# Reordering the two groups behind the recurrent stage of a fused four-layer graph kernel

## The chip, the cores and the metric

The kernel runs on all 8 cores of one Trainium2 chip, each with an eighth of the batch (8 of 64 items). The metric is the device time in microseconds (us) of the slowest core, median of several runs. Engines are named as in the profile: PE (TensorE matmuls), PEld (its weight loads), DVE (VectorE), ACT (ScalarE), POOL (GpSimd), SP (the engine that issues DMAs).

## The reference

Four layers follow one another, each added to its input and normalised over the last axis of 128:

```python
x = _layernorm(x + L0(x))            # attention over 256 edges, softmax by source node
x = _layernorm(x + L1(x, adj))       # two graph convolutions with relu, then LSTM sweeps of length 1, 2, 3, 4
x = _layernorm(x + L2(x, adj))       # h = relu(x@w1_loop + adj@(x@w1_neigh) + b1), again with w2; (x + h) * 0.5
x = _layernorm(x + L3(x, adj))       # scores = q @ k.T / sqrt(128) + adj under a causal mask; softmax; @ v @ Wo
```

x is 64 x 128 nodes x 128 channels in f32, and adj is 128 x 128. The sweeps of L1 are the recurrent stage. In L3 the kernel uses two weight products: (Wq Wk^T), by which one projection of x gives what is multiplied with x itself to the scores, and (Wv Wo), by which one projection gives values that already hold the output weights. They are called the attention weight product below.

## The kernel before

A core's 8 items form two groups, 0 and 1, of four items each. A group's tile is 128 x 512 (4 items of 128 nodes or channels side by side). Each group owns four of the eight PSUM banks, `bank(g, 0)` to `bank(g, 3)`. Every operation on a group on PE is either one product with 512 columns (two passes in f32, shown as x2) or four with 128 columns (shown as x8; a transpose of f32 is one pass, so x4). Nothing is scheduled by a program: each engine has its instructions in the order in which the code writes them, and semaphores (`S[...]`) tie the engines together. So an instruction that waits holds up all that stands behind it on its engine.

The layernorm of L0 (`layernorms`, L1007 for the scaling): DVE takes the moments of both groups, POOL raises the variance to the power of -0.5, and DVE scales the eight 128 x 128 tiles one by one, each with its own semaphore count. PE meanwhile runs nine products on a constant tile (`keep_warm(KEEP_WARM, ...)`, L386) and two row products (L511), and then takes the scaled tiles one by one (L374).

The recurrent stage (L539 on PE, L750 and L770 on ACT, L1025 to L1041 on DVE) alternates the groups. At its end PE computes the attention weight product (L585, L586) into bank(1, 3), ACT copies it into `w3T` (L791), and PE waits for the last hidden state of group 1 (`with_h(1)`, L561).

Behind it, for each group g, in this data order (the semaphore is what the next step waits for):

- DVE scales x2 (`new_x2`); PE transposes it (`turn_and_spread`, L380) and multiplies it with the adjacency (L374, `ax2_mm`); ACT copies x2T; DVE copies ax2 (L1082) and ACT makes `x2_three` (L802).
- `conv1` (L599, L601), then ACT `relu_h1` (an evacuation at L795 into h1T); `conv2_neighbours` (L374), ACT `keep_n2` (L795), `conv2_loop` (L374) and `conv2_spread` (L613, `conv_mm`).
- DVE `add_conv` (L1088) and `conv_moments` (L986, L989); ACT `root_of(2, g)` (L826), a square root that needs ACT's Sqrt table; DVE `new_x3` (L999, L1007), which counts x3_ok tile by tile.
- PE `turn` (L380 on x3), a copy to x3T, `attention_queries` (L625), a copy to q3, `attention_scores` (L630, onto the mask that `mask_under_scores` laid there at L617), `attention_values` (L374), a copy to v3.
- DVE `row_maxima` (L1097); ACT `exponentials` (L820), which needs the Exp table; DVE `probabilities` (L1109); PE `turn_probabilities` (L380); a copy to pT; PE `attend` (L650) onto x3 that `x3_under_result` laid there (L640); DVE moments, ACT `root_of(3, g)` with the Sqrt table again, DVE `shift_for_result`, and the scaling on ACT (`result`, L836) and, for half of group 1, on DVE (L1137); then the DMA out.

`load_table` (L831) is a dummy activation of one element that has ACT's table changed ahead of need. It stands three times: Sqrt behind `keep_n2(1)`, Exp behind `root_of(2, 1)`, Sqrt behind `keep_pT(0)`. The orders of the three engines stand at the end of their blocks, as lists of calls.

Of the kernel before, what the change touches and what calls it, by code (L numbers as in the profile page):

```python
# [33 lines left out]
KEEP_WARM = 9  # L34
# [10 lines left out]
def build(nc, B, E, HEADS, SKIPS, xt, xn, idx, w_q, early, late, lstm_w, lbias, row_bias, const, out):  # L45
# [18 lines left out]
    with ctx:  # L64
# [137 lines left out]
        def bank(g, k):  # L202
            return ps[:, 4 * g + k, :]
# [162 lines left out]
        def _(pe):  # L366
# [141 lines left out]
            keep_warm(KEEP_WARM, bank(1, 2))  # L508
# [6 lines left out]
            for g in range(G):  # L515
                project(bank(g, 2), x1[:, g, :], adjT, ready="x1_ok", g=g).then_inc(S["ax1_mm"], 1)
                mm(bank(g, 1), rb_rows[:, 1, :], per_group_row(rs_plain[:]), start=True, stop=False,
                   skip_group_check=True)
# [65 lines left out]
            pe.wait_ge(S["s_late"], 16)  # L584
            mm(bank(1, 3)[:, 0:P], wqT, wkT, start=True, stop=True)  # L585
            mm(bank(1, 3)[:, P:2 * P], wvT, wo, start=True, stop=True).then_inc(S["w3_mm"], 1)  # L586


            def turn_and_spread(g):
                if g == 1:  # L590
                    pe.wait_ge(S["w3_ok"], 1)
                mm(bank(g, 3), one_rows[:], per_group_row(rb_rows[:, 2, :]), start=True, stop=False,
                   skip_group_check=True)
                transposes(bank(g, 1), x2[:, g, :], "x2_ok", g).then_inc(S["x2T_mm"], 1)
                project(bank(g, 0), x2[:, g, :], adjT).then_inc(S["ax2_mm"], 1)
# [50 lines left out]
            def attend(g):  # L646
# [5 lines left out]
                m.then_inc(S["zz_mm"], 1)  # L652
# [3 lines left out]
            turn_and_spread(0)  # L656
            conv1(0)
            turn_and_spread(1)
            conv2_neighbours(0)
            conv1(1)  # L660
            conv2_loop(0)
            conv2_neighbours(1)
            conv2_spread(0)
            conv2_loop(1)
            conv2_spread(1)
            mask_under_scores(0)
            mask_under_scores(1)
            keep_warm(2, bank(1, 0))
            turn(0)
            attention_queries(0)  # L670
            turn(1)
            attention_scores(0)
            attention_queries(1)
            attention_values(0)
            attention_scores(1)
            attention_values(1)
            x3_under_result(0, 0, GRP)
            turn_probabilities(0)
            x3_under_result(1, 0, GRP // 2)
            attend(0)  # L680
            turn_probabilities(1)
            x3_under_result(1, GRP // 2, GRP // 2)
# [4 lines left out]
        def _(act):  # L687
# [51 lines left out]
            evacuate(y_s, 0, "y_mm", "y_ok")  # L739
            evacuate(ax1, 2, "ax1_mm", "ax1_ok")  # L740
# [49 lines left out]
            act.wait_ge(S["w3_mm"], 1)  # L790
            copy(w3T[:].rearrange("p k n -> p (k n)"), bank(1, 3)[:, 0:2 * P]).then_inc(S["w3_ok"], 1)  # L791

# [48 lines left out]

            keep_x2T(0)
# [3 lines left out]
            keep_n2(0)  # L846
            three_x2(1)
            relu_h1(1)
            keep_n2(1)
# [382 lines left out]
```

## Time and profile before

| what | value |
|---|---|
| device time, three runs | 128.8 us median (128.54 to 129.34) |
| device time of the profiled execution | 128.96 us |
| its span, slowest core (core 6) | 127.0 us |
| spans of the eight cores | 122.5 to 127.0 us |
| granted TensorE clock, mean of a core | 0.979 to 0.997 |
| from the start of `with_h(1)` to the end of the span | 91.88 to 127.0 us |

The span runs from the first to the last instruction of the core; the device time holds about 2 us more. All times in the rows are us from the start of the span of core 6, unless marked ns.

### The profile page before, as it was taken

Reading aid. Unit: us, or ns where it says so; the run is one execution under the profiler, and the core shown is the slowest. Engines: PE = TensorE matmul, PEld = TensorE weight load, DVE = VectorE, ACT = ScalarE, POOL = GpSimd, SP = SyncE. Lnnn points to the kernel's source line nnn. Section 1 sums busy time; section 2 is a strip of 40 time slices with the busy share of each in tenths; the row PEclk is TensorE's granted clock in tenths of the full one; section 3 lists DMA queues with packets and bytes.
Section 4 is the critical chain, followed back from the end, with each engine's and each line's share of the span. In section 5 each row is a group of like instructions: output and inputs, shape, how many; then the busy total and the mean of one; then the engine's idle time right before and its main releaser. Section 6 shows DMA issues by size and latency. Waiting matters only on the chain.

```text
span 127.0 us, 1816 instructions; the slowest of 8 cores (122.5 to 127.0 us)
## 1 busy us (share of the span) xinstructions
PE 112.2 (88%) x643; PEld 86.3 (68%) x645; DVE 71.8 (57%) x240; ACT 67.0 (53%) x176; POOL 14.8 (12%) x39
## 2 busy tenths in 40 slices
PE   5659999999999997999989997989799999799820
PEld 1158956449869775877979897978586684278620
DVE  1814457889892015437366546455894229768761
ACT  4044560601105679595776776685534561835871
POOL 6942000000060003122000000000311000000000
PEclk9999999999999999999999999999999999999998
DMA  2899940000000000000000000000000000000004
GB/s 67 99 351 330 299 201 6 0 0 3 0 0 0 0 5 3 0 0 0 0 0 5 0 0 0 0 0 5 0 0 0 3 0 0 0 5 0 0 6 159
DMA packets 2312, 4.91 MB, mean 39 GB/s; under 512 B 512, under 2 KB 896, under 8 KB 2304
## 3 DMA queue, kind: packets, MB, share of 16 engines
q1 hardware_dynamic: 2016, 4.48, 11.6%
q10 hardware_dynamic: 288, 0.33, 1.1%
q8 instruction: 5, 0.08, 0.3%
q14 instruction: 3, 0.02, 0.1%
HBM read 4.28 MB, written 0.52 MB: 38 GB/s over the span
## 4 chain that ended last, share of the span: by engine, by line
PE 66%; DVE 13%; ACT 11%; DMA 5%; issue 2%; SPq 0%; ACTq 0%
PE ps L539 21%; PE ps L374 11%; DMA xT<-xt 5%; ACT gate_t L750 5%; PE ps L472 3%; PE ps L395 3%; PE ps L447 3%; PE ps L501 3%; DVE stats L986 3%; ACT tanh_c L770 2%; PE ps L650 2%; PE ps L630 2%; DVE uw L1028 2%; PE ps L561 2%; PE ps L420 2%
## 5 line engine op out<-in xcount | busy, mean ns | idle before, releaser
L750 ACT ACTIVATE gate_t<-ps,gate_bias 128x128 f32<-128x128 f32 (+2 forms) x78 | 26.7, 410 | 7.5 <-PE ps L539 7.3
L539 PE MATMUL ps<-hid,lw 128*128 128x128 f32 (+2 forms) x96 | 15.2, 306 | 0.5 <-DVE hid L1041 0.5
L539 PEld LDWEIGHTS ps<-hid,lw 128*128 128x128 f32 x96 | 13.5, 191 | 1.4 <-DVE hid L1041 0.9
L539 PE MATMUL ps<-h_all,lw 128*128 128x256 f32 x52 | 12.3, 389 | 0.8 <-DVE h_all L1041 0.7
L539 PEld LDWEIGHTS ps<-h_all,lw 128*128 128x128 f32 x52 | 9.6, 189 | 3.8 <-DVE h_all L1041 1.6
L343 POOL TENSOR_TENSOR rstd<-var_eps,mhalf 128x4 f32<-128x4 f32 x4 | 4.2, 1042 | 60.4 <-DVE var_eps L994 60.4
L770 ACT ACTIVATE tanh_c<-gate_t 128x256 f32<-128x256 f32 (+2 forms) x22 | 7.7, 357 | 6.1 <-DVE gate_t L1031 5.0
L1025 DVE SCALAR_TENSOR_TENSOR gate_t<-gate_t 128x256 f32<-128x256 f32 (+2 forms) x10 | 3.9, 393 | 11.7 <-ACT gate_t L750 11.7
L1028 DVE SCALAR_TENSOR_TENSOR uw<-gate_t 128x256 f32<-128x256 f32 (+2 forms) x12 | 6.0, 496 | 5.5 <-ACT gate_t L750 5.5
L539 PE MATMUL ps<-h_quads,lw 128*128 128x128 f32 x60 | 7.9, 278 | 0.8 <-DVE h_quads L1041 0.7
L539 PEld LDWEIGHTS ps<-h_quads,lw 128*128 128x128 f32 x60 | 7.2, 192 | 1.3 <-DVE h_quads L1041 1.3
L539 PE MATMUL ps<-h_thirds,lw 128*128 128x168 f32 x44 | 7.3, 313 | 0.6 <-DVE h_thirds L1041 0.6
L1041 DVE SCALAR_TENSOR_TENSOR hid<-gate_t,tanh_c 128x128 f32<-128x128 f32 (+2 forms) x12 | 3.9, 329 | 6.3 <-ACT tanh_c L770 6.3
L539 PEld LDWEIGHTS ps<-h_thirds,lw 128*128 128x128 f32 x44 | 6.6, 188 | 1.2 <-issue 1.2
L386 PE MATMUL ps<-warm 128*128 128x512 bf16 x17 | 5.9, 498 | 1.6 <-DVE warm L878 1.5
L986 DVE BATCH_NORM_STATS2 stats<-ps 128x6 f32<-128x128 f32 x24 | 5.3, 285 | 1.8 <-PE ps L650 0.9
L395 PE MATMUL ps<-wq,xT 128*128 128x128 f32 x16 | 4.0, 429 | 2.6 <-DMA xT<-xt 2.6
L395 PEld LDWEIGHTS ps<-wq,xT 128*128 128x128 f32 x16 | 3.6, 330 | 3.6 <-issue 3.5
L1007 DVE TENSOR_SCALAR x<-ps,moments,rstd 128x128 f32<-128x128 f32 x16 | 5.4, 406 | 0.4 <-POOL rstd L343 0.4
L386 PEld LDWEIGHTS ps<-warm 128*128 128x128 bf16 x19 | 2.1, 117 | 4.6 <-issue 2.2
L737 ACT ACTIVATE y_s<-ps 128x512 f32<-128x512 f32 x2 | 1.2, 598 | 6.9 <-PE ps L501 6.9
L374 PE MATMUL ps<-we,x 128*128 128x128 f32 x32 | 4.8, 292 | 0.0
(194 smaller groups left out, 212.4 us busy)
## 6 DMA issues: line engine op xcount, KB each, us to landing
lw<-lstm_w SPq DMA_DIRECT2D x3, 512.0 KB, 12.3
wl<-late SPq DMA_DIRECT2D x1, 704.5 KB, 9.8
xT<-xt SPq DMA_DIRECT2D x2, 256.0 KB, 6.7
x<-xn SPq DMA_DIRECT2D x1, 512.0 KB, 11.8
out<-o_s SPq DMA_DIRECT2D x2, 256.0 KB, 2.1
we<-early ACTq DMA_DIRECT2D x1, 256.5 KB, 6.7
lw<-lstm_w SPq DMA_DIRECT2D x1, 256.0 KB, 6.8
rb<-row_bias SPq DMA_DIRECT2D x1, 192.0 KB, 6.7
```

What stands on the lines that cost most here:

```text
L343: nc.gpsimd.tensor_tensor(rstd[:, j, g, :], var_eps[:, j, g, :], mhalf[:], ALU.pow).then_inc(S["rstd_ok"], 1)
L374: m = mm(tile(dst, b), tile(src_s, b), w, start=start, stop=True, skip_group_check=not start)
L386: mm(at, warm[:, 0:P], warm[:], start=True, stop=True)
L395: m = mm(tile(bank(g, 0), b), xT[:, g * GRP + b, :], wq[:], start=True, stop=True)
L539: m = mm(gate_at(k, g, q), lw[:, mat, q, :], h, start=opens and q == gates[0], stop=True, skip_group_check=True)
L750: return activation(gate_t[:, g, k % 2, q, 0:w], gate_at(k, g, q), ACT.Tanh, scale=0.5 if p == 1 else 0.25, bias=gate_bias[:, p - 1, q:q + 1])
L770: activation(tanh_c[:, g, k % 2, 0:w], gate_t[:, g, (k + 1) % 2, SLOT_S, 0:w], ACT.Tanh, scale=0.5).then_inc(S["l_tanh"], 1)
L986: m = v.bn_stats(stats[:, j, g, b, :], src(b))
L1007: v.tensor_scalar(tile(dst, b), src(b), moments[:, j, g, b, 0:1], rstd[:, j, g, b:b + 1], ALU.subtract, ALU.mult).then_inc(S[ok], 1)
L1025: v.scalar_tensor_tensor(out=cell, in0=now[:, SLOT_I, 0:w], scalar=1.0, in1=now[:, SLOT_G, 0:w], op0=ALU.add, op1=ALU.mult).then_inc(S["l_ ...
L1028: done(v.scalar_tensor_tensor(out=uw[:, g, :, 0:w], in0=now[:, SLOT_F:SLOT_I + 1:2, 0:w], scalar=1.0, in1=now[:, SLOT_G:SLOT_S + 1, 0:w][: ...
L1041: return v.scalar_tensor_tensor(out=out, in0=one, scalar=1.0, in1=other, op0=ALU.add, op1=ALU.mult)
```

## The change

On PE: KEEP_WARM falls from 9 to 6, and the attention weight product moves from the end of the recurrent stage into the gap of the first layernorm, ahead of these products, with its wait for the late weights (`s_late`); the warm products now write bank(0, 2). PE waits for `w3_ok` before the first product on group 1 there. ACT copies `w3T` between the evacuations of y_s and of ax1. Behind the recurrent stage the calls on PE, ACT and DVE are written in another order, in which group 0 comes first. Four evacuations change engine: ax2 of group 1, v3 of group 1 and x3T of group 1 go from DVE to ACT, pT of group 0 from ACT to DVE. The two warm products ahead of the attention are gone. `attend` signals after two items and after four, and DVE starts the moments of group 1's result at the first of the two signals.

```diff
-KEEP_WARM = 9
+KEEP_WARM = 6
...
-            keep_warm(KEEP_WARM, bank(1, 2))
+            pe.wait_ge(S["s_late"], 16)
+            mm(bank(1, 2)[:, 0:P], wqT, wkT, start=True, stop=True)
+            mm(bank(1, 2)[:, P:2 * P], wvT, wo, start=True, stop=True).then_inc(S["w3_mm"], 1)
+            keep_warm(KEEP_WARM, bank(0, 2))
...
             with_h(1)
-            turn_and_spread(0)
+            turn_x2(0)
+            spread_x2(0)
             conv1(0)
-            turn_and_spread(1)
+            turn_x2(1)
             conv2_neighbours(0)
+            conv2_loop(0)
+            conv2_spread(0)
+            spread_x2(1)
             conv1(1)
-            conv2_loop(0)
+            mask_under_scores(0)
             conv2_neighbours(1)
-            conv2_spread(0)
+            turn(0)
             conv2_loop(1)
             conv2_spread(1)
...
# ACT
             keep_n2(0)
+            keep_ax2(1)
             three_x2(1)
+            load_table(ACT.Sqrt)
             relu_h1(1)
+            root_of(2, 0)
             keep_n2(1)
-            load_table(ACT.Sqrt)
-            root_of(2, 0)
             keep_x3T(0)
+            keep_queries(0)
             root_of(2, 1)
             load_table(ACT.Exp)
-            keep_queries(0)
+            keep_x3T(1)
             exponentials(0)
+            keep_attention_values(1)
             exponentials(1)
-            keep_pT(0)
             load_table(ACT.Sqrt)
             keep_pT(1)
...
# DVE
             new_x2(1)
-            keep_ax2(1)
             add_conv(0)
             conv_moments(0)
+            new_x3(0)
             add_conv(1)
-            new_x3(0)
             conv_moments(1)
             new_x3(1)
-            keep_x3T(1)
             row_maxima(0)
+            keep_attention_values(0)
             keep_queries(1)
-            keep_attention_values(0)
+            probabilities(0)
             row_maxima(1)
-            probabilities(0)
-            keep_attention_values(1)
+            keep_pT(0)
             probabilities(1)
...
             def moments_of_result(g):
-                moments_when(3, g, lambda b: result_tile(g, b), "zz_mm")
+
+                dve.wait_ge(S["zz_mm"], 2 * g + 1 if g == G - 1 else 2 * g + 2)
+                for b in range(GRP):
+                    if g == G - 1 and b == GRP // 2:
+                        dve.wait_ge(S["zz_mm"], 2 * G)
+                    m = v.bn_stats(stats[:, 3, g, b, :], result_tile(g, b))
```

What stands in a row on PE in the convolution stage, in the kernel before, from the product of group 1's x2 with the adjacency to the end of the stage (h1T with `wl` is `conv2_neighbours` or `conv2_loop`, four products each, n2 with `we` is `conv2_spread`):

```order
L374 MATMUL ps<-we,x2_49 128x128 x4
L374 MATMUL ps<-wl,h1T_52 128x128 [waits h1T_ok]
L374 MATMUL ps<-wl,h1T_52 128x128 x3
L599 MATMUL ps<-x2T_50,wl 128x512 [waits x2T_ok]
L601 MATMUL ps<-ax2_51,wl 128x512 [waits ax2_ok]
L374 MATMUL ps<-wl,h1T_52 128x128 x4
L374 MATMUL ps<-wl,h1T_52 128x128 [waits h1T_ok]
L374 MATMUL ps<-wl,h1T_52 128x128 x3
L613 MATMUL ps<-n2_53,we 128x512 [waits n2_ok]
L374 MATMUL ps<-wl,h1T_52 128x128 x4
L613 MATMUL ps<-n2_53,we 128x512 [waits n2_ok]
```

And in the changed kernel, from `conv2_neighbours(0)` on:

```order
L374 MATMUL ps<-wl,h1T_52 128x128 [waits h1T_ok]
L374 MATMUL ps<-wl,h1T_52 128x128 x7
L613 MATMUL ps<-n2_53,we 128x512 [waits n2_ok]
L374 MATMUL ps<-we,x2_49 128x128 x4
L599 MATMUL ps<-x2T_50,wl 128x512 [waits x2T_ok]
L601 MATMUL ps<-ax2_51,wl 128x512 [waits ax2_ok]
L617 MATMUL ps<-mask,ident 128x512
L374 MATMUL ps<-wl,h1T_52 128x128 [waits h1T_ok]
L374 MATMUL ps<-wl,h1T_52 128x128 x3
L380 MATMUL ps<-ident,x3_56 128x128 [waits x3_ok] x4
L374 MATMUL ps<-wl,h1T_52 128x128 x4
L613 MATMUL ps<-n2_53,we 128x512 [waits n2_ok]
```

Group 0's second convolution now stands ahead of group 1's product with the adjacency and its first convolution; one mask product and the transposes of group 0's x3 stand in the middle of group 1's second convolution.

ACT at the same place, in the kernel before, from the copy of group 0's n2:

```order
L795 ACTIVATE n2_53<-ps 128x512 [waits n2_mm]
L802 ACTIVATE x2_three_54<-x2_49 128x512 [waits x2_ok]
L795 ACTIVATE h1T_52<-ps,wl 128x512 [waits h1T_mm]
L795 ACTIVATE n2_53<-ps 128x512 [waits n2_mm]
L831 ACT_TABLE_LOAD
L831 ACTIVATE table_in<-ones 128x1
L826 ACTIVATE root<-moments,ln_eps 128x4 [waits mv_ok]
L795 ACTIVATE x3T_57<-ps 128x512 [waits x3T_mm]
L826 ACTIVATE root<-moments,ln_eps 128x4 [waits mv_ok]
```

And in the changed kernel, from the same copy:

```order
L796 ACTIVATE n2_53<-ps 128x512 [waits n2_mm]
L796 ACTIVATE ax2_51<-ps 128x512 [waits ax2_mm]
L803 ACTIVATE x2_three_54<-x2_49 128x512 [waits x2_ok]
L832 ACT_TABLE_LOAD
L832 ACTIVATE table_in<-ones 128x1
L796 ACTIVATE h1T_52<-ps,wl 128x512 [waits h1T_mm]
L827 ACTIVATE root<-moments,ln_eps 128x4 [waits mv_ok]
L796 ACTIVATE n2_53<-ps 128x512 [waits n2_mm]
L796 ACTIVATE x3T_57<-ps 128x512 [waits x3T_mm]
L796 ACTIVATE q3_58<-ps 128x512 [waits q3_mm]
```

The copy of ax2 of group 1 is new here, and the first table load now stands ahead of the h1T copy of group 1 instead of behind the last n2 copy; the second square root now stands behind the copy of group 0's queries.

PE at the head of the attention stage, in the kernel before, from `attention_queries(0)`:

```order
L625 MATMUL ps<-x3T_57,w3T 128x512 [waits x3T_ok]
L380 MATMUL ps<-ident,x3_56 128x128 [waits x3_ok] x4
L630 MATMUL ps<-x3T_57,q3_58 128x128 [waits q3_ok]
L630 MATMUL ps<-x3T_57,q3_58 128x128 x3
L625 MATMUL ps<-x3T_57,w3T 128x512 [waits x3T_ok]
L374 MATMUL ps<-w3T,x3T_57 128x128 x4
L630 MATMUL ps<-x3T_57,q3_58 128x128 [waits q3_ok]
```

And in the changed kernel:

```order
L625 MATMUL ps<-x3T_57,w3T 128x512 [waits x3T_ok]
L374 MATMUL ps<-w3T,x3T_57 128x128 x4
L630 MATMUL ps<-x3T_57,q3_58 128x128 [waits q3_ok]
L630 MATMUL ps<-x3T_57,q3_58 128x128 x3
L640 MATMUL ps<-x3_56,ident 128x512
L617 MATMUL ps<-mask,ident 128x512
L380 MATMUL ps<-ident,x3_56 128x128 [waits x3_ok] x4
L625 MATMUL ps<-x3T_57,w3T 128x512 [waits x3T_ok]
L374 MATMUL ps<-w3T,x3T_57 128x128 x4
```

Group 0's values, scores and x3 under its result, and group 1's mask, now stand ahead of the transposes of group 1's x3.

## Rows read from the trace of the kernel before

**Rows 1.** The page's part on engines: busy time, share of the span, instructions.
```profile
PE 112.2 (88%) x643; PEld 86.3 (68%) x645; DVE 71.8 (57%) x240; ACT 67.0 (53%) x176; POOL 14.8 (12%) x39
```

**Rows 2.** Windows: the two stretches behind the recurrent stage; us, busy by engine, PEclk, DMA share, GB/s.
```profile
91.90:107.50 15.60, 15.55 (x84) 10.77 (x85) 8.96 (x34) 6.59 (x11) 1.01 (x1) 1.00 0.00 1
107.50:124.00 16.50, 12.49 (x75) 8.90 (x73) 12.29 (x52) 11.03 (x33) 0.00 (x0) 1.00 0.02 8
```

**Rows 3.** Timeline, first layernorm's gap: start, us, engine, line, operation, [idle before <-releaser].
```profile
34.23 1.89 PE L386 MATMUL ps<-warm 128*128 128x512 bf16 x8
...
35.77 0.82 PE L511 MATMUL ps<-rb_rows,rs_rows 128*128 128x512 f32 x2
...
36.09 2.64 DVE L1007 TENSOR_SCALAR x<-ps,moments,rstd 128x128 f32<-128x128 f32 x8
...
36.55 1.45 PE L374 MATMUL ps<-we,x 128*128 128x128 f32 x8
...
38.03 0.60 ACT L737 ACTIVATE ax<-ps 128x512 f32<-128x512 f32 x1 [5.07 <-PE ps L374]
```

**Rows 4.** Timeline, end of the recurrent stage.
```profile
90.55 0.39 PE L585 MATMUL ps<-wl 128*128 128x128 f32 x2
...
91.41 0.35 ACT L791 COPY w3T<-ps 128x256 f32<-128x256 f32 x1
...
91.88 1.16 PE L561 MATMUL ps<-half_ident,h_quads 128*128 128x128 f32 x8 [0.72 <-DVE h_quads L1041]
```

**Rows 5.** Chain of waits, convolution stage to queries: start, us, engine, written tile, line.
```profile
97.46 1.79 PE ps L374 x16
99.24 0.86 PE ps L599 x2
...
103.80 0.70 DVE u_s L1088
...
104.53 0.89 DVE stats L986 x4
...
108.44 0.39 DVE moments L989 x4
...
108.85 0.30 ACT root L826
...
109.17 1.28 ACT L831
...
110.67 0.50 ACT q L795
```

**Rows 6.** Chain of waits, group 1's maxima to its last square root.
```profile
115.20 0.70 DVE nmax L1097
...
115.93 1.51 ACT p L820 x8
...
119.20 0.45 PE ps L380 x4
...
119.68 0.61 ACT pT L795
...
120.33 1.17 PE ps L650 x8
...
121.52 0.90 DVE stats L986 x4
...
122.86 0.31 ACT root L826
```

**Rows 7.** Timeline, four groups of instructions on ACT and DVE behind the recurrent stage.
```profile
101.00 0.69 ACT L795 ACTIVATE h1T<-ps,wl 128x512 f32<-128x512 f32 x1 [0.60 <-PE ps L601]
...
109.40 1.12 DVE L1007 TENSOR_SCALAR x<-u_s,moments,rstd 128x128 f32<-128x128 f32 x4
...
117.69 0.88 DVE L1109 TENSOR_SCALAR p<-p,rinv 128x128 f32<-128x128 f32 x4
...
121.32 1.51 ACT L836 ACTIVATE o_s<-ps,shift,rstd 128x128 f32<-128x128 f32 x4 [0.44 <-DVE shift L1132]
```

More of the change, by code:

```diff
@@ L515, in _ @@
             for g in range(G):
+                if g == 1:
+                    pe.wait_ge(S["w3_ok"], 1)
                 project(bank(g, 2), x1[:, g, :], adjT, ready="x1_ok", g=g).then_inc(S["ax1_mm"], 1)
@@ L581, in _, with turn_x2 @@
             residual(1)
[L584 to L591, printed above, removed]
+            def turn_x2(g):
                 mm(bank(g, 3), one_rows[:], per_group_row(rb_rows[:, 2, :]), start=True, stop=False,
@@ L594, in turn_and_spread, with spread_x2 @@
                 transposes(bank(g, 1), x2[:, g, :], "x2_ok", g).then_inc(S["x2T_mm"], 1)
+            def spread_x2(g):
                 project(bank(g, 0), x2[:, g, :], adjT).then_inc(S["ax2_mm"], 1)
@@ L739, in _ @@
             evacuate(y_s, 0, "y_mm", "y_ok")
+            act.wait_ge(S["w3_mm"], 1)
+            copy(w3T[:].rearrange("p k n -> p (k n)"), bank(1, 2)[:, 0:2 * P]).then_inc(S["w3_ok"], 1)
             evacuate(ax1, 2, "ax1_mm", "ax1_ok")
@@ L788, in _ @@
                         other_gates(*u)
-            act.wait_ge(S["w3_mm"], 1)
-            copy(w3T[:].rearrange("p k n -> p (k n)"), bank(1, 3)[:, 0:2 * P]).then_inc(S["w3_ok"], 1)
             def evacuate_one(g, dst, k, ready, ok, func=ACT.Copy, **kw):
@@ L840, in keep_pT, with keep_ax2, keep_attention_values @@
                 evacuate_one(g, pT, 0, "pT_mm", "pT_ok")
+            def keep_ax2(g):
+                evacuate_one(g, ax2, 0, "ax2_mm", "ax2_ok")
+            def keep_attention_values(g):
+                evacuate_one(g, v3, 3, "v3_mm", "v3_ok")
             keep_x2T(0)
@@ L1124, in keep_queries, with keep_pT @@
                 v.tensor_scalar(q3[:, g, :], bank(g, 1), SCALE, None, ALU.mult).then_inc(S["q3_ok"], 1)
+            def keep_pT(g):
+                dve.wait_ge(S["pT_mm"], g + 1)
+                v.tensor_copy(pT[:, g, :], bank(g, 0)).then_inc(S["pT_ok"], 1)
             def moments_of_result(g):
-                moments_when(3, g, lambda b: result_tile(g, b), "zz_mm")
+                dve.wait_ge(S["zz_mm"], 2 * g + 1 if g == G - 1 else 2 * g + 2)
[3 more added lines that the diff above has]
+                    m = v.bn_stats(stats[:, 3, g, b, :], result_tile(g, b))
+                done(m)
+                for b in range(GRP):
+                    m = v.bn_aggr(moments[:, 3, g, b, :], stats[:, 3, g, b, :])
+                m.then_inc(S["mv_ok"], 1)
             def shift_for_result(g):
```

20 lines of the change are left out of this document (9 added, 11 removed).

## The prediction

> **What bounds the kernel now.** I read the page's part on engines first [rows 1]: PE is busy for 112.2 of 127.0 us, DVE for 71.8 and ACT for 67.0. So PE is the engine to watch, but a share over the whole span says nothing of a stretch. The windows behind the recurrent stage say more [rows 2]. From 91.9 to 107.5 PE is busy for 15.55 of 15.60 us: there its own work is the bound, and an order can't make it shorter. From 107.5 to 124.0 it is busy for 12.49 of 16.50 us, and its last product ends at 120.33 + 1.17 = 121.50 [rows 6], so of 14.0 us it idles 1.5. There the bound is a ring of short waits, each engine for the other. The granted clock is 1.00 in both windows, the level of 2.4 GHz. Last I followed the chain of waits through these stretches [rows 5, 6]: PE to the last convolution, then DVE and ACT by turns, and at the end group 1's maxima, exponentials, transposes, `attend`, moments, root. What ends last is group 1's attention. That is what the change must bring forward, and it is the group that the change puts second.
>
> **The first layernorm's gap.** Before, nine warm products (eight shown, 1.89 us, so 0.21 each) and two row products lead up to 36.59 (35.77 + 0.82) [rows 3]. After, the weight product (two products of 128 columns at 0.22, an eighth of 1.79 [rows 5]) takes 0.44 and six warm products 1.26, together 1.70 instead of 1.89. PE is there 0.2 us earlier, and gains nothing: DVE starts to scale at 36.09, one tile per 0.33 us (2.64 for eight), so the first tile is there at about 36.5, when PE now starts (36.55) [rows 3], and the last at 38.7 whatever PE does. Both ends: a gain of at most 0.2 us, and a loss of at most 0.44 if three fewer warm products did not make room. ACT's copy of the product (0.35 [rows 4]) falls in the 5.07 us that ACT idles ahead of ax1 [rows 3] and meets nobody. I take 0.
>
> **The end of the recurrent stage.** The weight product and its copy go from here. PE idles 0.72 us behind them, waiting for the last hidden state, and ACT's copy ends at 91.76 with nothing to do until the x2 transposes [rows 4]. What is late next is the same hidden state at 91.88. I take 0, and no reason allows a gain or a loss over 0.1.
>
> **The convolution stage, step by step.** Up to the transposes of group 1's x2 PE's order is unchanged; in the chain it is through with them at 97.46. The costs that I use: four products of 128 columns 0.89 (1.79 for two such sets), one product of 512 columns 0.86, transposes 0.45, an evacuation on ACT 0.6, on DVE 0.7, and 0.05 to 0.1 us for PE to start after a wait [rows 5 to 7].
>
> - After, PE does `conv2_neighbours(0)` and `conv2_loop(0)` (98.35, 99.24) and `conv2_spread(0)` to 100.10. DVE's `add_conv(0)` starts at about 100.1 instead of 103.80 [rows 5]. This is the lead, 3.7 us.
> - `spread_x2(1)` to 101.0; ACT copies ax2 to 101.6 while PE does the first product of `conv1(1)`; the second ends at 102.7. Before, it ended at 100.96, since ACT's h1T copy starts at 101.00 [rows 7]. Group 1 is 1.75 us late.
> - ACT, behind its ax2 copy: `three_x2(1)` to 102.2, then the table load. A load takes 1.28 us, and the next real activation starts 1.50 us after the load did (109.17 to 110.67 [rows 5]). So the h1T copy of group 1 starts at 103.6 instead of 102.75. PE fills 0.86 of the wait with the mask product and idles 0.75 us. Before, the load stood ahead of nothing but group 0's root, whose moments aren't there before 105.8 (104.53 + 0.89 + 0.39 [rows 5]). This is the price of the new place: 0.85 us on group 1's path.
> - h1T is there at 104.3. `conv2_neighbours(1)` ends at 105.3. Group 0's moments were ready at 102.2, but its root is queued behind that load and that copy: 104.3 to 104.6, then reciprocal and tiles of 0.28 to 105.95 (0.55 from root to first tile, 1.12 for four [rows 5, 7]). The transposes wait for them, a further 0.3 us, to 106.1. `conv2_loop(1)` 107.0, `conv2_spread(1)` 107.85. Before, group 1's spread ended 0.89 + 0.86 behind group 0's, which `add_conv(0)` puts at about 103.65 [rows 5], so at 105.4: group 1's convolution is 2.5 us late.
>
> **The attention stage.** PE goes on without a gap: queries 0 to 108.7, values 0 to 109.6, scores 0 to 110.55, x3 under the result to 111.4, mask 1 to 112.25. DVE has meanwhile added group 1's convolution at 108.0, taken the moments to 109.9 (0.70, 0.89, 0.39), had the root at 110.4 and scaled all tiles by 111.7 [rows 5, 7]. Before, they were there at 110.5. So of the 2.5 us DVE has won back 1.3, because it no longer interleaves the two groups, and PE adds 0.5 by taking the transposes only at 112.25. They end at 112.7; ACT copies x3T to 113.5; queries 1 to 114.5; values 1 to 115.4; DVE's query copy to 115.3; scores 1 to 116.5; maxima 0.70; the exponentials start at 117.3, against 115.93 before [rows 6]. Group 1 is now 1.35 us late.
>
> Here it wins back a part. Before, group 0's pT copy stood on ACT behind group 1's exponentials, and `attend(0)` stood on PE ahead of group 1's transposes [rows 6]: group 1's probabilities were ready (117.69 + 0.88 = 118.57 [rows 7]) while the transposes ran at 119.2. After, DVE has scaled group 0's probabilities by 116.4 and taken group 1's maxima by 117.3 when PE has transposed the former (117.4), and copies pT of group 0 at once (117.5 to 118.15); `attend(0)` runs 118.2 to 119.35, and the transposes wait for nothing but their tiles. Exponentials end at 118.8, reciprocal and four tiles (0.22 + 0.88) at 119.9, transposes at 120.25, pT copy at 120.9, `attend(1)` from 121.0 instead of 120.33. That is 0.7 late. Taking the moments in halves saves the first two tiles' 0.45 us only as far as DVE is free, which it is not before 121.9; they end at 123.2. The last root, queued behind ACT's four tiles of group 0 (1.51 us [rows 7]; from 121.95), starts at 123.4 instead of 122.86. Everything behind it is unchanged.
>
> **The sum.** 0 + 0 + 0.55, rounded to +0.6 for the small start-ups. On the profiled execution of 128.96 us (span 127.0 and 2 us around it) that gives 129.5; it lies 0.16 above the median of 128.8, so against the median I expect 129.4. The moved evacuations I cost at nothing but what stands above: ACT's exponentials of group 0 end at 114.9 and those of group 1 start at 117.3, and the v3 copy (115.6 to 116.2) falls between; DVE's pT copy ends at 118.15, 0.7 us before group 1's exponentials do. Were that cover gone, each would cost its own 0.6 to 0.7.
>
> **The rivals.** A measurement of this kernel can tell about 1% (1.3 us) from no change.
>
> *The lead fills PE's gaps (faster).* If the attention stage ran without the 1.5 us of PE idle time, and the two warm products (0.4) are gone too, the time would be 128.8 - 1.9 = 126.9. For it: the lead of 3.7 us is real. Against it: the idle time moves, for group 1's chain from x3T to `attend` has nothing of group 0 left to lie beside. Chance 0.10.
>
> *The load costs nothing (no change).* If the table load were under way while ACT waits for ax2, group 1 would be 0.85 us less late, group 0's tiles would not hold up PE, and the end would come out within 0.2 us of before: 128.8. Against it: the order on ACT puts it behind the ax2 copy and `three_x2(1)`, and the load in the rows starts only when the activation ahead of it has ended (108.85 + 0.30, then 109.17 [rows 5]). Chance 0.15.
>
> *The lag reaches the end (slower).* Group 1's exponentials are 1.35 us late. My recovery rests on one place: DVE must finish the pT copy of group 0 and ACT its Sqrt load before group 1's probabilities and transposes. If group 0's chain is 0.7 us later than I have it, the DVE queue (pT copy ahead of `probabilities(1)`) delays group 1 itself, and nothing is recovered: 128.8 + 1.4 = 130.2. Chance 0.14.
>
> *A load that closes ACT for twice as long (slower).* From rows: if the second use of a table costs another 1.28 us behind the load, the one load on the path makes group 1 1.3 us later still, which the end has no slack for: 128.8 + 0.6 + 1.3 = 130.7. The rows speak against it: 1.50 us from the load to the next real activation [rows 5]. Chance 0.03. The Trainium skill ("ScalarE: Activation LUTs", section "What ACT_TABLE_LOAD costs") has such a rule: it puts the load at 1283 ns, as the trace does, and adds about 1380 ns of drain for each switch. By it the copy would start 2.7 us after the load and the estimate would be about 130.8; by the row it is 1.5 us. The trace doesn't agree with the drain.
>
> That the change doesn't do what it says I leave aside: the orders stand in the code as they are written. A fall of the clock I leave aside as well, since the longest idle time of PE that I get (0.95 us, for x3T of group 1) is of the size of the 0.72 us ahead of 91.88, behind which the clock was still at 1.00 [rows 2, 4].
>
> **How the numbers follow.** The forecast has 0.58, the four rivals 0.10, 0.15, 0.14 and 0.03. Predicted: 129.4, and its own range is 128.8 to 130.0. Half of the faster rival's way (-0.7, 128.1) and most of the slower ones' (130.6) belong to the 8 in 10. Faster by over 1% is the first rival, 0.10. Slower by over 1% are the last two, and a tail of the forecast: 0.18. The rest, 0.72, is within 1%.
>
> **What would show it.** In the profile of the changed kernel: `add_conv(0)` 3.5 to 4 us earlier, at about 100.1; the table load directly ahead of the h1T copy of group 1, and PE idle 0.7 to 0.8 us behind the mask product; the second `add_conv` at about 108; exponentials of group 1 at 117.3; `attend(1)` at 121.0; the last root at 123.4 (times on a core whose `with_h(1)` starts at 91.9). The stretch up to there should be equal to within 0.2 us. I am wrong if the h1T copy doesn't wait for the load, if `attend(1)` starts before 120.4 or after 121.7, or if the difference lies ahead of the last hidden state.

## The result and the profile after

The changed kernel takes 129.53 us in the median of 20 runs (128.45 to 130.5); the kernel before takes 128.85 us (20 runs, 128.18 to 129.47). The ratio is 1.0044, with a 95% interval of 1.0023 to 1.0065: slower by 0.6 us, which 20 runs a side resolve, and inside the 1% that the prediction called no change. The forecast was 129.4. Runs in which a die's cores took over 1% longer at a lower granted clock, or that lay over 1.5% above the fastest of their kernel, are left out of every ratio: two of 20 here (which leaves the median at 129.53), and of the experiments below two of ten in e4_pT_on_act (141.91 and 129.61 us), two of six in e5_new_order (137.17 and 135.53 us), one of twelve in e8_fillers (379.79 us) and two of the kernel before beside them.

The profiled execution took 129.44 us, with a span of 127.5 us on core 6 and spans of 123.6 to 127.5 us over the cores. `with_h(1)`, the last product of the recurrent stage, starts at 91.62 us, against 91.88 [rows 4]. That difference of 0.26 us lies ahead of the first edit: DVE starts to scale in the first layernorm 0.27 us earlier (35.82 against 36.09), and from there to `with_h(1)` it is 55.80 us, against 55.79. Two cores of one execution differ by up to 4.5 us in the same way (`with_h(1)` starts at 87.4 to 91.9 us over the cores of the kernel before). So all places behind are told below as the time since the start of `with_h(1)`, which agrees within 0.03 us over all eight cores in these two profiles. These places show the whole result:

| us since `with_h(1)` | before | after |
|---|---|---|
| h1T copy of group 1 starts (ACT) | 9.12 | 11.84 |
| `add_conv(0)` (DVE) | 11.92 | 8.42 |
| `add_conv(1)` (DVE) | 13.85 | 16.24 |
| first exponential of group 0 (ACT) | 21.25 | 21.59 |
| first exponential of group 1 (ACT) | 24.05 | 25.58 |
| `attend(1)` (PE) | 28.45 | 29.27 |
| last root (ACT) | 30.98 | 31.57 |
| last scaling on ACT starts | 31.72 | 32.32 |

The change in the end is 0.60 us, all of it behind `with_h(1)`. Group 0's lead is 3.50 us at its `add_conv` and gone at its exponentials, which start 0.34 us later than before.

The windows of the changed kernel, to be read against [rows 2] (the second one up to the end of the last product, 120.89 + 1.16):

```profile
91.90:107.50 15.60, 14.97 (x84) 10.36 (x84) 7.66 (x31) 7.55 (x13) 1.01 (x1) 1.00 0.00 1
107.50:122.05 14.55, 12.78 (x73) 9.10 (x71) 10.32 (x41) 9.09 (x27) 0.00 (x0) 1.00 0.00 1
```

In the first window PE idled 0.05 us before and now idles 0.63 us. In the second it idles 14.55 - 12.78 = 1.8 us, against 1.5. So the lead of group 0 didn't fill PE's gaps: there are some 0.8 us more of them. The granted clock is 1.00 in both.

The first layernorm's gap in the timeline, against [rows 3]:

```profile
34.19 1.46 PE L386 MATMUL ps<-warm 128*128 128x512 bf16 x6
...
34.39 0.37 ACT L743 COPY w3T<-ps 128x256 f32<-128x256 f32 x1 [1.70 <-PE ps L510]
...
35.30 0.81 PE L514 MATMUL ps<-rb_rows,rs_rows 128*128 128x512 f32 x2
...
35.82 2.64 DVE L1016 TENSOR_SCALAR x<-ps,moments,rstd 128x128 f32<-128x128 f32 x8
...
36.28 1.45 PE L374 MATMUL ps<-we,x 128*128 128x128 f32 x8 [0.17 <-DVE x L1016]
```

PE is through with its row products at 36.11 and waits for the first scaled tile, which DVE began at 35.82; it starts 0.46 us behind DVE's start, exactly as before (36.09 to 36.55). The weight product's copy (the ACT row) ends at 34.76, in a gap.

The chain of waits behind the recurrent stage, against [rows 5, 6]; columns are start, us, engine, written tile, line:

```profile
100.93 0.60 ACT ax L796
101.52 0.52 ACT x_three L803
...
102.06 1.28 ACT L832
...
103.56 0.58 ACT h1T L796
...
104.19 1.16 PE ps L374 x8
...
112.24 0.45 PE ps L380 x4
...
117.20 1.51 ACT p L821 x8
...
118.94 0.87 DVE p L1118 x4
...
121.81 1.50 ACT o_s L837 x4
123.31 0.19 ACT root L827
```

Three things are to be seen. The chain leaves PE at 100.93 and runs over ACT until 104.14: the ax2 copy, the tripled x2, the table load and its dummy, and only then the h1T copy. From 104.19 to 112.69 it lies on PE alone, with work of both groups. And at the end ACT's four tiles of group 0's result (121.81) stand ahead of the last root.

The timeline at the places on which the sum rested, against [rows 5, 6, 7]:

```profile
91.62 1.16 PE L566 MATMUL ps<-half_ident,h_quads 128*128 128x128 f32 x8 [1.16 <-DVE h_quads L1050]
...
100.04 0.69 DVE L1097 SCALAR_TENSOR_TENSOR u_s<-ps,x_three 128x512 f32<-128x512 f32 x1 [3.22 <-PE ps L613]
...
104.19 1.16 PE L374 MATMUL ps<-wl,h1T 128*128 128x128 f32 x8 [0.62 <-ACT h1T L796]
...
111.48 0.68 DVE L1106 TENSOR_REDUCE nmax<-ps 128x4 f32<-128x512 f32 x1
...
112.08 0.60 PE L380 MATMUL ps<-ident,x 128*128 128x128 f32 x4
...
112.72 0.60 ACT L796 ACTIVATE x3T<-ps 128x512 f32<-128x512 f32 x1 [1.00 <-PE ps L380]
113.21 0.36 ACT L821 ACTIVATE p<-ps,nmax 128x128 f32<-128x128 f32 x1
...
113.36 1.13 PE L625 MATMUL ps<-x3T,w3T 128*128 128x512 f32 x2 [0.69 <-ACT x3T L796]
...
118.73 0.18 DVE L1115 RECIPROCAL rinv<-rowsum 128x4 f32<-128x4 f32 x1 [0.70 <-ACT p L821]
...
120.89 1.16 PE L650 MATMUL ps<-v,pT 128*128 128x128 f32 x8 [0.69 <-ACT pT L796]
```

`add_conv(0)`, the row at 100.04, starts 8.42 us after `with_h(1)`, where before it started 11.92 us after: the lead of 3.5 us. PE idles 1.16 us ahead of `with_h(1)` (0.72 before), 0.62 us ahead of `conv2_neighbours(1)` and 0.69 us for the x3T copy of group 1.

The rows from 111.48 to 113.21 show where group 0's lead went. PE ended its scores at 110.5, but `row_maxima(0)` stands on DVE behind the scaling of group 1's x3 and starts at 111.48. And group 0's exponentials stand on ACT behind the copy of group 1's x3T, which waits until 112.72 for PE. So the two queues hold group 0 until group 1 has come up.

### The profile page after: what moved, and what is told of

Same layout as the page of the kernel before. It is cut to its first block, busy times and chain, and to the rows that moved or that the text cites. A ratio compares the mean times of both kernels' runs of the same rounds, so it can differ in the third digit from the quotient of the medians.

```text
span 127.5 us, 1809 instructions; the slowest of 8 cores (123.6 to 127.5 us)
## 1 busy us (share of the span) xinstructions
PE 111.4 (87%) x640; PEld 85.7 (67%) x640; DVE 70.7 (55%) x238; ACT 67.8 (53%) x178; POOL 14.4 (11%) x39
## 4 chain that ended last, share of the span: by engine, by line
PE 66%; DVE 13%; ACT 12%; DMA 5%; issue 2%; SPq 0%; ACTq 0%
PE ps L544 22%; PE ps L374 11%; DMA xT<-xt 5%; ACT gate_t L754 4%; PE ps L472 3%; PE ps L447 3%; PE ps L501 3%; PE ps L395 3%; DVE stats L995 2%; ACT tanh_c L774 2%; PE ps L380 2%; DVE uw L1037 2%; PE ps L566 2%; PE ps L630 2%; PE ps L625 2%; PE ps L420 2%
## 5 line engine op out<-in xcount | busy, mean ns | idle before, releaser
L386 PE MATMUL ps<-warm 128*128 128x512 bf16 x14 | 5.1, 523 | 1.5 <-DVE warm L887 1.5
L374 PEld LDWEIGHTS ps<-we,x 128*128 128x128 f32 x32 | 4.4, 190 | 1.2 <-DVE x L1016 0.6
L374 PEld LDWEIGHTS ps<-wl,h1T 128*128 128x128 f32 x32 | 3.9, 193 | 1.5 <-ACT h1T L796 1.5
```

What stands on the lines that cost most here:

```text
L374: m = mm(tile(dst, b), tile(src_s, b), w, start=start, stop=True, skip_group_check=not start)
L386: mm(at, warm[:, 0:P], warm[:], start=True, stop=True)
```

## The experiments

My theory after the result: group 1's path paid for two placements. One is the table load ahead of its h1T copy. The other is PE work of group 0 and a mask that stand ahead of the transposes of group 1's x3. DVE's pT copy then wins a part back. The rival for each is that the item is hidden behind another wait, so that the lag comes from the order as a whole. Each edit below is to the changed kernel if nothing else is said. The kernel before, timed beside them, had medians of 128.91 to 129.02 us; the changed kernel was not timed beside them again, and stands for comparison at its 129.53 us and 1.0044 (1.0023 to 1.0065). Medians and ratios are of the counted runs; the ratio is worked out beside the kernel before, and can differ by up to 0.003 from a quotient of medians.

| run | runs counted | us median | ratio to before | 95% interval |
|---|---|---|---|---|
| e1_load_early | 12 | 128.91 | 0.9989 | 0.9962 to 1.0015 |
| e2_two_loads | 6 | 131.66 | 1.0203 | 1.0165 to 1.0241 |
| e3_gap_only | 12 | 129.15 | 1.0014 | 0.9983 to 1.0046 |
| e4_pT_on_act | 8 | 130.52 | 1.0094 | 1.0061 to 1.0127 |
| e5_new_order | 4 | 127.39 | 0.9860 | 0.9827 to 0.9893 |
| e6_nine_warm | 12 | 129.58 | 1.0030 | 1.0008 to 1.0052 |
| e7_whole_moments | 12 | 129.88 | 1.0064 | 1.0032 to 1.0096 |
| e8_fillers | 11 | 129.01 | 1.0005 | 0.9982 to 1.0029 |
| e9_fillers_load | 12 | 128.34 | 0.9938 | 0.9913 to 0.9964 |

Against the changed kernel the intervals part e1, e2, e5 and e9. Those of e6 and e7 overlap its interval, and those of e4 and e8 touch it at the edge, so for these the profiles decide. They resolve more: apart from e2_two_loads, the eight cores of one profile agree within 0.06 us at every place. In us since `with_h(1)`:

| run | h1T copy 1 | `add_conv(1)` | exponentials 1 | `attend(1)` | last root |
|---|---|---|---|---|---|
| changed kernel | 11.84 | 16.24 | 25.58 | 29.27 | 31.57 |
| e1_load_early | 11.13 | 15.54 | 24.88 | 28.57 | 30.87 |
| e2_two_loads (core 5) | 13.34 | 17.73 | 27.07 | 30.77 | 33.07 |
| e2_two_loads (core 3) | 13.35 | 19.40 | 28.74 | 32.44 | 34.75 |
| e3_gap_only | 9.12 | 13.84 | 24.04 | 28.43 | 30.97 |
| e4_pT_on_act | 11.85 | 16.23 | 25.57 | 29.90 | 32.27 |
| e5_new_order | 10.87 | 15.00 | 23.61 | 27.30 | 29.60 |
| e6_nine_warm | 11.85 | 16.24 | 25.60 | 29.28 | 31.58 |
| e7_whole_moments | 11.84 | 16.24 | 25.58 | 29.27 | 31.81 |
| e9_fillers_load | 11.12 | 15.53 | 24.13 | 27.84 | 30.13 |
| e10_fillers_look | 11.84 | 16.23 | 24.84 | 28.54 | 30.83 |

**e1_load_early: the table load's place.**

```diff
             keep_n2(0)
+            load_table(ACT.Sqrt)
             keep_ax2(1)
             three_x2(1)
-            load_table(ACT.Sqrt)
             relu_h1(1)
```

> The changed kernel with the Sqrt table load moved from behind three_x2(1) to behind keep_n2(0), into the 2.11 us in which ACT idles ahead of its ax2 copy. My theory (the place of the load is the whole of the loss, the rest of the new order is worth nothing): the h1T copy of group 1 starts 11.1 us after with_h(1) instead of 11.84, PE's idle time ahead of conv2_neighbours(1) shrinks from 0.62 us to at most 0.15, group 1's exponentials start 0.7 us earlier than in the changed kernel, and the time is 0.7 us below it, 128.8 to 128.9 us, ratio to before 0.999 to 1.000. Rival (the lag of group 1 comes from the order on PE, the load only fills a wait): no more than 0.2 us better than the changed kernel, ratio 1.003 or more.

Measured: 128.91 us, ratio 0.9989, so level with before. The timeline of the run (core 7):

```profile
99.20 1.28 ACT L832 ACT_TABLE_LOAD   x1
...
101.29 0.60 ACT L796 ACTIVATE ax<-ps 128x512 f32<-128x512 f32 x1 [0.59 <-PE ps L374]
...
103.11 0.69 ACT L796 ACTIVATE h1T<-ps,wl 128x512 f32<-128x512 f32 x1 [0.70 <-PE ps L601]
...
103.85 1.16 PE L374 MATMUL ps<-wl,h1T 128*128 128x128 f32 x8
```

The load now lies where ACT waited for the ax2 product, and 0.59 us of that wait is still left behind it. The h1T copy follows the product that it reads (its 0.70 us of idle time is the wait for `conv1(1)`), and PE has no wait worth a bracket ahead of `conv2_neighbours(1)`. Every place behind moves by 0.70 us, to the last root; the copy itself moves by 0.71. The rival (0.2 us or less) is out. The first half of the expectation's sentence, that the load's place is the whole of the loss, falls with e8_fillers below.

**e2_two_loads: a second load at the same place.**

```diff
             three_x2(1)
+            activation(table_in[:, 0:1], ones[:, 0:1], ACT.Ln)
             load_table(ACT.Sqrt)
```

> The changed kernel with one more table load (an Ln of one element) ahead of the Sqrt load, at the same place. If the load stands on group 1's path with its full price and nothing at the end absorbs it: 1.4 to 1.5 us more than the changed kernel, 131.0 us, ratio to before 1.015 to 1.017, and the next real activation starts 1.5 us after the second load. If the end has slack behind group 1's lag: less than 1.0 us more. If a switch of tables costs a drain beside the load, as the Trainium skill has it (ScalarE: Activation LUTs, What ACT_TABLE_LOAD costs): some 2.7 us more for the added one.

Measured: 131.66 us, ratio 1.0203, 2.1 us above the changed kernel and not 1.5 (the two intervals together leave 1.5 to 2.6). The profile shows the 1.5 and a part of the rest. On six of the eight cores the last root is 33.06 to 33.13 us behind `with_h(1)`, 1.50 us later than in the changed kernel: the load's full price and nothing absorbed. On cores 0 and 3 it is 2.85 and 3.18 us later. The timeline of core 3:

```profile
101.07 1.28 ACT L856 ACT_TABLE_LOAD   x1
...
102.57 1.28 ACT L832 ACT_TABLE_LOAD   x1
...
103.98 0.67 ACT L796 ACTIVATE h1T<-ps,wl 128x512 f32<-128x512 f32 x1
...
104.70 1.16 PE L374 MATMUL ps<-wl,h1T 128*128 128x128 f32 x8 [2.13 <-ACT h1T L796]
...
106.43 1.92 PE L374 MATMUL ps<-wl,h1T 128*128 128x128 f32 x8
...
108.14 1.85 PE L613 MATMUL ps<-n,we 128*128 128x512 f32 x2
```

Its windows over the same stretch (us, busy by engine, PEclk, DMA share, GB/s):

```profile
100.00:104.50 4.50, 2.57 (x6) 0.68 (x4) 1.03 (x8) 4.46 (x7) 0.00 (x0) 1.00 0.00 0
104.50:106.40 1.90, 1.70 (x12) 1.46 (x13) 1.29 (x5) 0.84 (x3) 0.00 (x0) 1.00 0.00 0
106.40:110.10 3.70, 3.70 (x12) 2.61 (x12) 0.07 (x1) 0.69 (x2) 0.00 (x0) 0.54 0.00 0
```

And PE's timeline on core 5, where this didn't happen:

```profile
105.26 1.16 PE L374 MATMUL ps<-wl,h1T 128*128 128x128 f32 x8 [2.13 <-ACT h1T L796]
...
106.97 1.06 PE L374 MATMUL ps<-wl,h1T 128*128 128x128 f32 x8
```

PE idled 2.13 us on both cores. On core 3 the granted clock then fell to 0.54 for 3.7 us, mostly the level of 1.2 GHz: `conv2_loop(1)` took 1.92 us instead of 1.06, `conv2_spread(1)` 1.85 instead of 1.02. The metric is the slowest core. In this execution that is core 3 with a span of 129.5 us, and the slowest of the six at full clock, core 4, has 129.2, since its `with_h(1)` starts 1.44 us later than core 3's (92.07 against 90.63). So the fall of the clock, though it costs core 3 itself 1.68 us, lifts the chip's time by about 0.3 us. The other 0.3 us stay open: the interval holds them, and so does the spread of the cores' starts. As to the loads themselves, the second starts 1.50 us after the first and the h1T copy 1.41 us after the second; that is the row's price and the 1.50 us at the end of the six cores say the same. The Trainium skill ("ScalarE: Activation LUTs", section "What ACT_TABLE_LOAD costs") adds a drain of about 1.38 us to each switch of tables; these rows leave no room for it.

**e3_gap_only: the first part of the change alone**, made in the kernel before. Its diff is the change's own hunks on `KEEP_WARM`, on the weight product and on the copy of `w3T`, without the reordering.

> The kernel before with the first part of the change alone: the attention weight product and its copy in the gap of the first layernorm, six warm products instead of nine. My theory: nothing, ratio to before 0.999 to 1.001, PE waits 0.1 to 0.2 us for the first scaled tile. Rival (PE or its clock loses by the three warm products): 0.3 us or more above before, or a granted clock below 1.00 in the window behind the gap.

Measured: 129.15 us, ratio 1.0014 with an interval from 0.9983 to 1.0046, which holds both the expected 0.999 to 1.001 and the rival's 0.3 us. Behind `with_h(1)` nothing moves: 30.97 us to the last root, as before. PE at the first scaled tiles in its timeline:

```profile
37.08 1.44 PE L374 MATMUL ps<-we,x 128*128 128x128 f32 x8 [0.16 <-DVE x L1007]
```

It waits 0.16 us for DVE, as expected. The clock is 1.00 in the window behind. The times alone can't exclude a loss of 0.3 us, but the profile can: from DVE's first scaling to `with_h(1)` it is 55.76 us (core 4), against 55.79 before, and from there to the last root nothing moves.

**e4_pT_on_act: the recovery.**

```diff
             exponentials(1)
+            keep_pT(0)
             load_table(ACT.Sqrt)
...
             row_maxima(1)
-            keep_pT(0)
             probabilities(1)
```

> The changed kernel with the pT copy of group 0 back on ACT behind group 1's exponentials, where it stood before. My theory (that this copy on DVE is what lets group 1 win back 0.65 of its 1.35 us): attend(0) starts 1.1 us later, attend(1) 0.6 us later, and the time is 0.6 us above the changed kernel, 130.1 us, ratio to before 1.008 to 1.011. Rival (the copy's engine is hidden and the recovery comes from PE's order): within 0.2 us of the changed kernel, ratio 1.003 to 1.006.

Measured: 130.52 us, ratio 1.0094, which is 0.005 or 0.65 us above the changed kernel's 1.0044 (the medians lie 1.0 us apart); in the profile `attend(1)` is 0.63 us later and the last root 0.70 us. From the timeline of core 4:

```profile
119.15 0.61 ACT L796 ACTIVATE pT<-ps 128x512 f32<-128x512 f32 x1
...
119.81 1.16 PE L650 MATMUL ps<-v,pT 128*128 128x128 f32 x8 [1.50 <-ACT pT L796]
...
122.09 1.16 PE L650 MATMUL ps<-v,pT 128*128 128x128 f32 x8 [0.69 <-ACT pT L796]
```

PE idles 1.50 us for the copy, `attend(0)` starts 1.15 us later, and group 1's transposes stand behind it. So this one moved evacuation wins back 0.63 us of group 1's lag at `attend(1)`, and 0.70 us at the last root; the rival is out.

**e6_nine_warm: nine warm products beside the weight product.**

```diff
-KEEP_WARM = 6
+KEEP_WARM = 9
```

> The changed kernel with nine warm products again beside the weight product in the first layernorm's gap. PE reaches the first scaled tile 0.65 us later than in the changed kernel, 0.3 to 0.45 us behind the tile. My theory: DVE's pace of one tile per 0.33 us sets the end of the stretch, PE catches up within the first four tiles at 0.22 each, and the time stays, ratio to before 1.003 to 1.006. Rival: the lateness goes through, 0.4 us more, ratio 1.007 or more.

Measured: 129.58 us, ratio 1.0030, the changed kernel's own time. DVE starts to scale at 36.21 here (core 6). PE's timeline:

```profile
36.99 1.12 PE L374 MATMUL ps<-we,x 128*128 128x128 f32 x8
...
38.19 1.20 PE L374 MATMUL ps<-we,x 128*128 128x128 f32 x8
```

The row products end 0.94 us behind DVE's start, where in the changed kernel it was 0.29 (36.11 against 35.82): the 0.65 us of three more warm products. The first group's products on the four tiles then run at PE's pace (1.12 us, where [rows 3] has 1.45 at DVE's), and the second group's start 1.98 us behind DVE's start, as in the changed kernel, and wait for DVE's tiles as they did (1.20). The lateness ahead of a stretch that DVE paces is taken back within it.

**e7_whole_moments: without the halves.**

```diff
-                dve.wait_ge(S["zz_mm"], 2 * g + 1 if g == G - 1 else 2 * g + 2)
+                dve.wait_ge(S["zz_mm"], 2 * g + 2)
```

> The changed kernel with the moments of group 1's result taken only when all four items are there, as before. My theory: the halves are worth little, since DVE is free for them only 0.25 us before the last item and the last root waits behind ACT's four tiles of group 0: 0 to 0.15 us more than the changed kernel, ratio to before 1.004 to 1.007. Rival: the halves are worth the 0.45 us of two tiles: ratio 1.008 or more.

Measured: 129.88 us, ratio 1.0064, an interval that holds the rival's 1.008 too. In the profile the last root is 0.24 us later. From the timeline of core 6:

```profile
122.70 1.50 ACT L837 ACTIVATE o_s<-ps,shift,rstd 128x128 f32<-128x128 f32 x4 [0.44 <-DVE shift L1154]
122.98 0.89 DVE L1145 BATCH_NORM_STATS2 stats<-ps 128x6 f32<-128x128 f32 x4 [0.32 <-PE ps L650]
123.90 0.38 DVE L1148 BATCH_NORM_AGGREGATE moments<-stats 128x2 f32<-128x6 f32 x4
...
124.32 0.30 ACT L827 ACTIVATE root<-moments,ln_eps 128x4 f32<-128x4 f32 x1
```

DVE is free at 122.66 and waits 0.32 us for the last item; its moments end at 124.28, and now they and no longer ACT's four tiles (ended 124.20) set the root. In the changed kernel the moments end at 122.99 and ACT's four tiles at 123.31 by the chain, so there ACT's queue sets the root. The halves are worth 0.24 us, more than the 0 to 0.15 that I gave them and half of the rival's 0.45.

**e8_fillers and e10_fillers_look: PE work ahead of group 1's transposes.**

```diff
             attention_values(0)
+            mask_under_scores(1)
             attention_scores(0)
-            x3_under_result(0, 0, GRP)
-            mask_under_scores(1)
             turn(1)
+            x3_under_result(0, 0, GRP)
             attention_queries(1)
```

> The changed kernel with two calls moved on PE: the mask of group 1 ahead of group 0's scores, and x3 under group 0's result behind the transposes of group 1's x3 instead of ahead. My theory: the lag of group 1 has a second part beside the table load, 0.7 us in which PE does work that nobody waits for ahead of the transposes of group 1's x3; they then start as soon as DVE has scaled x3, group 1's exponentials start 24.9 us after with_h(1) instead of 25.58, group 0's start 0.7 us earlier too, and the time is 0.7 us below the changed kernel, 128.8 to 128.9 us, ratio to before 0.998 to 1.001. Rival (PE only idles longer for the copy of x3T and nothing is won): ratio 1.003 or more.

> The kernel of e8_fillers again for a profile, since the profiled execution of that run was disturbed. Group 1's exponentials start 24.9 us after with_h(1), against 25.58 in the changed kernel, the transposes of its x3 0.7 us earlier, and the last root 30.9 us after with_h(1) against 31.57.

Measured: 129.01 us, ratio 1.0005, level with before; the one run of e10_fillers_look took 128.50 us. From PE's timeline (e10_fillers_look, core 6):

```profile
110.24 1.05 PE L630 MATMUL ps<-x3T,q 128*128 128x128 f32 x8
111.13 0.80 PE L380 MATMUL ps<-ident,x 128*128 128x128 f32 x4
111.76 1.02 PE L640 MATMUL ps<-x,ident 128*128 128x512 f32 x2
112.62 1.12 PE L625 MATMUL ps<-x3T,w3T 128*128 128x512 f32 x2
```

The transposes (L380) follow the scores at 111.13 and take 0.80 us, so they wait for the last tiles a little, where in the changed kernel they took 0.60 and had waited for nothing. The product of 0.86 us on x3 (L640) now lies in the time in which ACT copies x3T. Group 1's exponentials are 0.74 us earlier, group 0's 0.73 us, and the last root 0.74 us. The rival is out: this is the second placement that group 1 paid for.

**e9_fillers_load: both.** The edits of e1_load_early and e8_fillers together.

> The same with the Sqrt table load behind keep_n2(0) as well. If the two prices are separate and add up: 1.4 us below the changed kernel, 128.1 to 128.2 us, ratio to before 0.992 to 0.996, group 1's exponentials 24.2 us after with_h(1). If they are the same wait counted twice: no better than either alone, ratio 0.998 or more.

Measured: 128.34 us, ratio 0.9938, the last root 1.44 us earlier than in the changed kernel (0.70 + 0.74). The two prices are separate and add up.

**e5_new_order: an order worked out from the same rows.** The edit in its main lines; beside them, and beside what the expectation names, x3 under group 1's result is laid in two halves behind `turn_probabilities(0)` and behind `attend(0)`, one place later each:

```diff
# PE
-            conv2_spread(0)
             spread_x2(1)
+            conv2_spread(0)
...
-            turn(0)
             conv2_loop(1)
+            turn(0)
             conv2_spread(1)
             attention_queries(0)
             attention_values(0)
+            mask_under_scores(1)
             attention_scores(0)
-            x3_under_result(0, 0, GRP)
-            mask_under_scores(1)
             turn(1)
+            x3_under_result(0, 0, GRP)
...
# ACT
             keep_x2T(0)
-            three_x2(0)
+            keep_ax2(0)
             relu_h1(0)
             keep_x2T(1)
+            three_x2(0)
             keep_n2(0)
+            load_table(ACT.Sqrt)
             keep_ax2(1)
-            three_x2(1)
-            load_table(ACT.Sqrt)
             relu_h1(1)
+            three_x2(1)
...
# DVE
-            keep_ax2(0)
             new_x2(1)
```

> A new order from the same reading, all of the work kept. Against the changed kernel: on ACT the Sqrt load stands behind keep_n2(0), the ax2 copy of group 0 is on ACT too, and three_x2 of each group stands behind the copies that PE waits for; on DVE x2 of group 1 is scaled without the ax2 copy ahead of it; on PE spread_x2(1) stands ahead of conv2_spread(0), conv2_loop(1) ahead of turn(0), and the mask of group 1 and x3 under group 0's result fill the waits for the query and x3T copies instead of standing ahead of the transposes of group 1's x3. Worked out with the durations of the two traces: group 1's exponentials start 23.4 us after with_h(1), against 25.58 in the changed kernel and 24.05 before; the time is 127.5 us, 1.9 below the changed kernel and 1.4 below before, ratio to before 0.987 to 0.992. Rival (the stage is bound by group 1's own chain behind its x3T, whatever the order ahead of it): no better than before, ratio 0.998 or more.

Measured: 127.39 us, ratio 0.9860 (0.9827 to 0.9893), just past the expected 0.987 to 0.992. By the medians it is faster than the kernel before by 1.6 us and than the changed one by 2.1; only four runs stand behind them. In the profile the last root comes 1.38 and 1.97 us earlier. From its chain of waits (core 1, `with_h(1)` at 91.93):

```profile
103.62 1.97 PE ps L374 x16
...
110.49 0.53 PE ps L380 x4
111.02 0.86 PE ps L640 x2
...
115.54 1.52 ACT p L821 x8
```

The chain stays on PE from `with_h(1)` to group 1's scores with no wait over 0.1 us ahead of `conv2_neighbours(1)`, and group 1's exponentials start 23.61 us behind `with_h(1)`, where I had 23.4. The rival, that group 1's own chain binds whatever stands ahead, is out.

## Why the prediction was right

It was right in size and, nearly everywhere, for the reason that it gave.

- **The gap of the first layernorm, taken at 0.** Right: e3_gap_only shows PE waiting 0.16 us for DVE's first tile, and e6_nine_warm shows that even 0.65 us more of warm products is taken back, since DVE sets the pace.
- **The end of the recurrent stage, taken at 0.** Right: in e3_gap_only the last root is 30.97 us behind `with_h(1)`, against 30.98, and in the changed kernel the stretch from DVE's first scaling to `with_h(1)` is the same to 0.01 us. What I left out is that PE, without the weight product, waits longer there for the hidden state: 1.16 us instead of 0.72.
- **The convolution stage.** The lead of group 0 was put at 3.7 us and is 3.50 (8.42 against 11.92). The second `add_conv` was to start at 108 for a `with_h(1)` at 91.9, so 16.1 behind it: 16.24. The load's place was priced at 0.85 us on the h1T copy and with 0.75 us of PE idle time; the idle time is 0.62, and e1_load_early gives 0.70 as what it costs at the end. The step is right, the size 0.15 too high. Group 1's convolution, put at 2.5 us late, is 2.39. The no-change rival that rested on it, a load under way while ACT waits, named 128.8 us. The changed kernel's rows refute it there (the load starts at 102.06, behind `x2_three`); e1_load_early brings about what it describes and measures 128.91.
- **The attention stage.** Exponentials of group 1 at 25.4 predicted, 25.58 measured, so that the lag there is 1.53 us and not 1.35; `attend(1)` at 29.1, 29.27 measured; last root at 31.5, 31.57 measured. Of this lag group 1 wins back 0.7 by `attend(1)` and 0.24 more by the halved moments, so that 0.6 is left. e4_pT_on_act shows the first of these, e7_whole_moments the second. The rival by which the lag reaches the end needed group 0's chain to be late at DVE's pT copy; DVE is through with that copy and waits 0.70 us for group 1's exponentials (the row at 118.73), as the prediction had it.
- **Mis-sized: "PE adds 0.5 by taking the transposes only at 112.25".** e10_fillers_look has 0.74 us for it. It is half of the cause, and I had spoken of it as a remainder and of the load as "the price of the new place". The 0.5 counted from the last scaled tile, but the transposes take the tiles one by one: in e10_fillers_look they start 0.93 us earlier, while DVE still scales.
- **Mis-sized: the halved moments.** I let them save DVE's time "only as far as DVE is free" and gave the edit about nothing; it is worth 0.24 us.
- **The rival of a load that closes ACT for twice as long** is excluded by the rows of e2_two_loads (1.50 and 1.41 us from a load to what follows).
- **The clock** I had left aside, since the longest idle time of PE in my schedule was 0.95 us. It stayed at 1.00 in the changed kernel. But the schedule had missed the longest wait, the 1.16 us ahead of `with_h(1)`, and had the one for x3T at 0.95, where it is 0.69. And e2_two_loads shows that a wait of 2.13 us on PE was followed by a fall on two cores of eight. My expectation for that run had no term for it.

What the 0.6 us are, then: 0.70 for a table load that was put ahead of a copy that PE waits for, 0.74 for PE work that nobody waited for ahead of transposes that somebody did, less the 0.85 us that the rest of the change wins. Take the two away (e9_fillers_load) and the change is 0.6% faster than before, its last root 0.85 us earlier.

Whether letting one group lead is worth anything is not shown. In the changed kernel the moved pT copy is worth 0.70 us at the last root and the halved moments 0.24, together 0.94; if these add up, they cover all of the 0.85, and nothing is left for the lead. That fits the rows: the lead of 3.50 us was spent before group 0's exponentials. No run has the old order with only the pT copy and the halves, which would tell; e5_new_order lets group 0 lead too and ends 1.38 us earlier than before, but it changes too much else.

What also stays open: I didn't part e5_new_order's last 0.53 us at the last root (29.60 against 30.13 in e9_fillers_load) between its PE, ACT and DVE edits.

## What to carry to other kernels

When two groups are set one behind the other, follow the one that comes second: its path decides, and each item put ahead of it on any engine's queue has to be one that it waits for anyway, or one that fits into a wait. A table load, or a product whose result is needed only later, belongs where that engine already idles, not where the next instruction in the queue is waited for. Follow the group that leads as well: a lead is worth only what the queues behind it let through. And an order written out by hand could be priced here to about 0.2 us by replaying the durations of a trace, engine by engine, before anything ran; the run in which the clock fell (e2_two_loads) is the one that it missed by more.

## What the runs showed of the hardware

In e2_two_loads PE was idle for 2.13 us on all eight cores, at the same place and between the same products. On cores 0 and 3 the granted clock fell behind it (0.54 over 3.7 us on core 3), and on the other six it stayed at 1.00. What PE had done before was the same too: `conv1(1)` and a mask product. The two cores lost 1.35 and 1.68 us more than the others by their last root, as much as the load that caused the wait cost them. Waits of up to 1.50 us on PE behind `with_h(1)` (e4_pT_on_act), and of 1.17 us ahead of it, were followed by no fall before PE's last product.

A second table load straight behind a first one costs 1.50 us, the same as the first (102.57 - 101.07 us, and 1.50 us at the last root of six cores), with no added time between them or behind.
